# Attention over gathered keys and values: the weights of a batch read from a PSUM bank, and one bank in place of two for the small sums

## The edit

For the attention over keys and values (`gat=False`) alone: the first of the two turned blocks in PSUM, the 128 weights of each edge position in a batch, is also copied to a new PSUM tile `held` with three slots of 128 columns, and the weighing reads its weights from there and not from `sm` in SBUF. `sm` is still written, for the `smalls` matmuls. The tile `held` takes a PSUM bank; the small sums have one bank where they had two, so `NSM` goes from 2 to 1.

```diff
             sums = [st.ps(f"sums{n}", [P, QE]) for n in range(2)]
-            smalls = [st.ps(f"smalls{n}", [P, QE]) for n in range(2)]
+            smalls = [st.ps("smalls", [P, QE])]
+            held = st.ps("held", [P, 512])
         NO, NSM = len(sums), len(smalls)
...
                 pt = p_turn[:, P:3 * P].rearrange("p (a t s) -> p a t s", a=2, s=NS)
                 nc.vector.tensor_copy(sm[:, b.c, :, 0:NS], pt[:, 0, :, :]).then_inc(sm_ready, 1)
+                if not gat:
+                    nc.vector.tensor_copy(held[:, b.c * P:(b.c + 1) * P], p_turn[:, P:2 * P])
                 nc.vector.tensor_tensor(sm[:, b.c, :, MR:SMW], pt[:, 1, :, :],
...
                 done(dve, sm_ready, 2 * (b.i + 1))
-                wts = sm[:, b.c, k * QT:(k + 1) * QT, :]
+                wts = sm[:, b.c, k * QT:(k + 1) * QT, :] if gat else \
+                    held[:, b.c * P + k * QT * NS:b.c * P + (k + 1) * QT * NS].rearrange("p (t s) -> p t s", s=NS)
```

## The computation

```python
q = (h @ qw + qb).reshape(n, H, HD)          # H = 8 heads of HD = 16
k = (h @ kw + kb).reshape(n, H, HD)
v = (h @ vw + vb).reshape(n, H, HD)
logits = (q[dst] * k[src]).sum(-1) * scale + (edge_attr @ ew + eb)
amax = jax.ops.segment_max(logits, dst, num_segments=n)
pe = jnp.exp(logits - amax[dst])
ssum = jax.ops.segment_sum(pe, dst, num_segments=n)
w = pe / jnp.clip(ssum[dst], 1e-06)
o = jax.ops.segment_sum(w[:, :, None] * v[src], dst, num_segments=n)
```

## The kernel as it stood

| | us |
|---|---|
| median of 3 runs | 14031.32 (14027.58 to 14049.18) |
| the profiled execution: time | 14097.18 |
| the profiled execution: span | 14095.5 |
| PE busy | 8661.7 (61%) |
| DVE busy | 6721.5 (48%) |
| ACT busy | 4203.0 (30%) |
| POOL busy | 6558.3 (47%) |

### One profiled run, no edit

The page is one execution under the profiler, slowest core; times in us unless marked ns, Lnnn a source line. Parts: engine busy times, 40 slices in busy tenths (PEclk is TensorE's granted clock), DMA queues, the critical chain, the costliest instruction groups (busy, mean ns, idle before and its releaser), DMA issues. The chain is left out here.

```text
span 14095.5 us, 223420 instructions
## 1 busy us (share of the span) xinstructions
PE 8661.7 (61%) x44330; PEld 6802.7 (48%) x44330; DVE 6721.5 (48%) x13576; ACT 4203.0 (30%) x19328; POOL 6558.3 (47%) x6618
## 2 busy tenths in 40 slices
PE   2566666665466656666355566566437777777774
PEld 1444444443344444444244445444336666766773
DVE  4555555555455555555544444444543333333335
ACT  0333333333233333333112222222103333333332
POOL 3555555553355555555155555555214444444441
PEclk8777777776677777777667777777657777777776
DMA  3333333332233333333244444444223333333332
GB/s 84 87 89 88 90 88 88 88 89 64 76 87 87 88 87 88 87 88 88 66 131 129 128 127 132 129 129 132 78 61 91 88 89 88 88 87 88 88 89 73
DMA packets 1712202, 1318.42 MB, mean 94 GB/s; under 512 B 623557, under 2 KB 1489166, under 8 KB 1711480
## 3 DMA queue, kind: packets, MB, share of 16 engines
q1 hardware_dynamic: 1471910, 772.17, 20.0%
q0 software_dynamic: 237088, 539.87, 14.9%
q10 hardware_dynamic: 2610, 1.32, 0.0%
HBM read 1252.35 MB, written 60.09 MB: 93 GB/s over the span
## 5 line engine op out<-in xcount | busy, mean ns | idle before, releaser
L579 POOL DMA_INDIRECT conv_gath<-b,conv_idx x3232 | 3261.2, 1009 | 3301.6 <-DMA conv_n<-in_n_b 2316.6
L615 PE MATMUL conv_sums<-conv_hot,conv_m 128*128 128x128 f32 x6464 | 1397.0, 367 | 2102.5 <-ACT conv_m L668 1572.0
L939 POOL DMA_INDIRECT gat_gath<-g,gat_idx x1616 | 1577.4, 976 | 2096.7 <-DVE gat_val L1192 1233.8
L615 PEld LDWEIGHTS conv_sums<-conv_hot,conv_m 128*128 128x128 f32 x6464 | 1215.1, 266 | 2492.1 <-ACT acc L656 1292.2
L939 POOL DMA_INDIRECT attn_gath<-kv,attn_idx x1616 | 1591.0, 985 | 1694.2 <-DVE attn_val L1192 896.3
L703 DVE TENSOR_REDUCE conv_var<-conv_sq 128x32 f32<-128x512 f32 x808 | 550.4, 681 | 2626.9 <-ACT conv_sq L645 2267.2
L654 ACT ACTIVATE acc<-conv_sums,acc 128x1 f32 x3232 | 844.8, 261 | 2391.2 <-remote 1792.8
L601 PEld LDWEIGHTS conv_z<-conv_win,conv_hotT 128*128 128x128 f32 x6464 | 989.9, 216 | 732.6 <-issue 715.5
L601 PE MATMUL conv_z<-conv_win,conv_hotT 128*128 128x128 f32 x6464 | 996.1, 298 | 227.7 <-issue 195.7
L1061 ACT COPY small<-attn_smalls 40x127 f32 x1616 | 417.3, 258 | 2261.4 <-remote 1294.8
L596 PE MATMUL conv_z<-conv_wblock,conv_ea 128*128 128x512 f32 x1616 | 1012.4, 714 | 69.8 <-DMA conv_n<-in_n_b 34.7
(11 more groups left out here) (364 smaller groups left out, 16556.7 us busy)
## 6 DMA issues: line engine op xcount, KB each, us to landing
conv_win<-a SPq DMA_DIRECT2D x3232, 64.0 KB
conv_places<-places SPq DMA_DIRECT2D x202, 512.0 KB
attn_win<-q SPq DMA_DIRECT2D x1616, 64.0 KB
gat_xeT<-in_xeT SPq DMA_DIRECT2D x404, 256.0 KB
conv_gath<-b,conv_idx POOLq DMA_INDIRECT x3232
attn_places<-places SPq DMA_DIRECT2D x101, 512.0 KB
gat_places<-places SPq DMA_DIRECT2D x404, 128.0 KB
attn_gath<-kv,attn_idx POOLq DMA_INDIRECT x1616
```

The lines of the kernel that those rows point to most:

```text
L579: pool.indirect_dma_start(gath[:, b.c * BQ + k, t, :], None, b_table, bass.IndirectOffsetOnAxis(ap=idx[:, b.c, k * QT + t:k * QT + t + 1], ...
L615: mm = nc.tensor.matmul(sums[so][:, t * P:(t + 1) * P], m[:, k, t * P:(t + 1) * P], hot[:, k, t, :], start=True, stop=True)
L939: pool.indirect_dma_start(gath[:, b.c * BQ + k, t, :], None, table, bass.IndirectOffsetOnAxis(ap=idx[:, b.c, k * QT + t:k * QT + t + 1], a ...
```

## Expected

It took no single engine as full in the changed stage, which it read as bound by a ring of gathers. Base 14031 plus 14 (copy) plus 5 (bank wait) gave 14050 us, range 13985 to 14140.

## Timing with the edit

About level: a run takes 0.32% more time than it did.

The changed kernel took 14097.60 us (median of 15 runs, 14034.61 to 14134.30) against 14047.64 us for the kernel before (15 runs, 14015.91 to 14067.61): ratio 1.0032, 95% interval 1.0020 to 1.0044, so about 45 us slower (28 to 62).

The account below looks back on a forecast made before the run.

Parts of the forecast that it names:

- a ring: Gathers in the changed stage: weighing frees a buffer, gather is issued, rows land late, product waits; VectorE work counts in part.
- counted the copy half: On VectorE: one more 128x128 copy out of PSUM, 281 ns in each of 101 batches, 28 us, half counted: 14 us.
- the wait for the bank: TensorE held at a quad's small sums until ScalarE's copies end, mostly where VectorE waits for gathers: 0.05 us a batch, 5 us.
- The 1.77 us: Time of one quad's copies on ScalarE, taken as 8028.34 - 8026.57 from the timeline before the change.
- The other side: Bank wait on the path with half of 1.77 us each batch, 90 us more; with copy in full 14150 us; slower 0.38.
- the weighing may become 4 ns longer: VectorE's weighing, 686 ns from SBUF, might near the product's 690 ns with one operand in PSUM; no gain seen.
- a faster kernel: Would need the weighing from SBUF to be holding up GpSimd's gathers, which no row shows; chance 0.20.
- The likeliest case: Whole kernel's time within 0.2% of before, chance 0.42.

## Review

### Why the prediction was right, and where it was short

The main cause of the 45 us: the small sums have one bank in place of two. With that alone the kernel took 1.0016 of before (1.0005 to 1.0027), 23 us (7 to 39), the largest part that was measured by itself. TensorE then stands at a quad's small sums until ScalarE has copied out the quad before (572 us of such idle records, none before) and makes some of the next queries later: VectorE's product of quad 1 waited for its queries 3 times in the trace before, 2 us in all, and 26 times after, 48 us. The second part is the added copy of the weights: four such copies took 1.0031 (1.0022 to 1.0040), so one is 11 us (8 to 14). One bank with four copies took 1.0043, about the sum. The bank's interval reaches below the copy's 11 us, so that it is the larger part is likely and not certain. The two parts make 34 us of 45 (28 to 62), or of 54 where the changed kernel ran again; the rest lies inside the intervals and has no owner.

Point by point:

- The prediction read the stage as a ring (weighing frees a buffer, the gather is issued, its rows land late, the product waits), so that VectorE's work counts in part, and counted the copy half, 14 us. The share was right: four copies of 114 us in all cost 44 us, a share of 0.4, and one costs 11 us. The copy starts 0.20 us, not 0.28, ahead of what follows, since instructions on VectorE overlap. That the ring is the reason was not tested.
- It said that the wait for the bank lands mostly where VectorE waits anyway, and took 0.05 us a batch, 5 us. The mechanism was right, the size was not, and this is the term that failed. Measured: 23 us with the bank alone, 0.23 us a batch. Of 572 us of wait records only 23 us of time came, since most of them replace idle time that TensorE had before (its whole idle time rose by 89 us in 2,963); but 5 us was a guess worked out from no row. The 1.77 us that it gives for one quad's copies runs to the start of the next quad's; the last of the copies started at 8028.06 and took 0.16, so they took 1.65 us. The other side named in the prediction, half of a quad's copies on the path in each batch (+90 us) and the copy in full (+28 us), had the right sign and was too much: a batch loses a quarter of what it said for the bank.
- It said that the weighing may become 4 ns longer. It became 6 ns shorter (686 to 680); with bank and copy kept and the weighing put back to SBUF the kernel took 1.0032, against 1.0038 for the full change beside it: no difference that can be told.
- It said that a faster kernel would need the weighing from SBUF to be holding up the gathers, and that no row shows it. The traces now show a little of it. GpSimd's rows for the gathers, 7100 to 9900 us, before and after:

```profile
L939 POOL DMA_INDIRECT attn_gath<-kv,attn_idx x1508 | 1486.9, 986 | 1318.8 <-DVE attn_val L1192 867.9 <-issue 450.9
```

```profile
L940 POOL DMA_INDIRECT attn_gath<-kv,attn_idx x1498 | 1446.6, 966 | 1354.9 <-DVE attn_val L1196 914.9 <-issue 440.0
```

  A gather got 20 ns shorter, and with the weighing back in SBUF, bank and copy kept, it took 978. From 7300 to 9900 us the mean is 977 to 986 ns in all seven kernels that weigh from SBUF and 966 to 971 in all four that weigh from PSUM. The Trainium skill, in VectorE: DVE Perf Modes, section Two Vector instructions with no wait between them, says that an instruction with two SBUF tensor inputs reads the second through an interface shared with GpSimd; these rows are in keeping with it, though they show the shorter time and not the interface. 16 gathers a batch gain 0.3 us on GpSimd, which waits 915 us for the weighing all the same. The gain goes into that wait.

The measured 14097.6 us lies in the predicted range, 13985 to 14140, and 48 us above the predicted 14050. That owes something to a wide range and something to the base: the sum started from 14031, a median of three runs, where fifteen gave 14047.64. The change itself was forecast as +19 us (14 + 5) and measured as +45. The likeliest case, no change beyond 0.2%, was wrong, since 0.32% is beyond it; the bank term was four to five times too small.

The Trainium skill's page PSUM — Partial Sum Buffer, section PSUM bank collisions raise a hardware error, says that two engines may not touch one bank in the same 32-partition quadrant at once. No run here tried it; it is why weights that VectorE reads at any time take a bank that TensorE leaves alone, and so why the small sums had to give up one.

What stays open: what released ScalarE and VectorE together at 8010.6 us in the trace of the changed kernel (both "remote"), and so how much of the bank's wait follows ScalarE's copies and how much something behind them. The weights held beside two full banks for the small sums were not tried: all eight banks are taken.

### What to carry to other kernels

- A buffer taken away shows up as a new "waited for" row. Its total can be far above the loss (572 us of rows, 23 us of time), because it replaces other idle rows of the same engine: compare the engine's whole idle time (89 us more here), and price the buffer by giving up it alone and timing that.
- Before a resource is spent to relieve an engine, read what that engine waits for. GpSimd stood idle for the weighing for 868 us in this stage before, so shorter gathers had little to give.
- When a fix makes a side effect (slots at another partition, another order of copies), run the side effect alone: without its control, the changed kernel with two buffers in one bank (1.0021) would have put the loss on the copy, when those two buffers alone took 1.0017.

### What was not expected of the hardware

- ScalarE's copies into two tiles in turn started 0.16 and 0.22 us apart; four in a row into the same tile, each waiting for the one before, 0.38 us apart (1.39 us for four). That order alone cost the kernel before 52 us.
- With the small sums' source at partition 64 and up, copies of nearly the same length (257 and 258 ns before, 261 and 262 with the two buffers in one bank) started 0.28 to 0.29 us apart in place of 0.16 and 0.22. The two buffers in one bank alone cost 24 us (10 to 38).
- The gathers of GpSimd, which only issue DMA, took 986 ns with the weighing's weights in SBUF and 966 with them in PSUM, from 7100 to 9900 us.
